# Centring and scaling the rows of four layer norms on GpSimd instead of VectorE

**Profile.** The page is one execution under the profiler, slowest core; times in us unless marked ns, Lnnn a source line. Parts: engine busy times, 40 slices in busy tenths (PEclk is TensorE's granted clock), DMA queues, the critical chain, the costliest instruction groups (busy, mean ns, idle before and its releaser), DMA issues.

```text
span 1123.0 us, 30006 instructions
## 1 busy us (share of the span) xinstructions
PE 1091.1 (97%) x10822; PEld 996.0 (89%) x10822; DVE 822.3 (73%) x2448; ACT 722.4 (64%) x2194; POOL 291.1 (26%) x396
## 2 busy tenths in 40 slices
PE   7999999999999999999999999999999999999886
PEld 6998989899898989989898998989899898998765
DVE  3557668787777877778787777878778787877674
ACT  3757485775848577584856748486684857747433
POOL 3102231322313133141313313231331313212231
PEclk8999999999999999999999999999999999999998
DMA  4000000000000000000000000000000000000000
GB/s 155 9 4 9 1 12 4 12 1 13 0 2 10 0 12 0 9 3 2 10 0 12 0 5 8 2 10 0 12 0 2 10 5 5 0 9 1 4 2 5
DMA packets 14154, 10.14 MB, mean 9 GB/s; under 512 B 3616, under 2 KB 13856, under 8 KB 13984
## 3 DMA queue, kind: packets, MB, share of 16 engines
q1 hardware_dynamic: 14112, 9.57, 2.8%
HBM read 8.52 MB, written 1.05 MB: 9 GB/s over the span
## 4 chain that ended last, share of the span: by engine, by line
PE 87%; DVE 8%; ACT 2%; issue 2%; POOL 1%; DMA 0%; DVEq 0%; POOLq 0%
PE core_bank L595 24%; PE core_bank L597 24%; PE layer_bank L607 7%; PE pre_bank L671 5%; PE layer_bank L739 3%; PE layer_bank L847 3%; PE pre_bank L647 3%; PE layer_bank L860 3%; PE layer_bank L751 2%; PE layer_bank L757 2%; PE layer_bank L829 2%; DVE F L1050 2%; PE pre_bank L816 1%; PE layer_bank L732 1%; DVE negmax L1081 1%
## 5 line engine op out<-in xcount | busy, mean ns | idle before, releaser
L597 PEld LDWEIGHTS core_bank<-F,EE 128*128 128x128 f32 x2560 | 314.1, 192 | 53.2 <-issue 30.5
L597 PE MATMUL core_bank<-F,EE 128*128 128x128 f32 x2560 | 340.5, 277 | 3.9 <-DVE F L1050 3.9
L595 PE MATMUL core_bank<-E_work 128*128 128x128 f32 x2048 | 269.6, 277 | 0.5 <-DVE F L1050 0.5
L595 PEld LDWEIGHTS core_bank<-E_work 128*128 128x128 f32 x2048 | 247.0, 192 | 4.8 <-issue 4.1
L922 ACT ACTIVATE EE<-core_bank 128x512 f32<-128x512 f32 x320 | 184.7, 604 | 60.7 <-PE core_bank L595 59.5
L1050 DVE SCALAR_TENSOR_TENSOR F<-E_work,core_bank 128x512 f32<-128x512 f32 x256 | 170.4, 676 | 66.4 <-ACT EE L922 64.3
L926 ACT ACTIVATE E_work<-core_bank 128x512 f32<-128x512 f32 x256 | 152.5, 606 | 50.8 <-PE core_bank L597 49.1
L1371 POOL TENSOR_TENSOR A<-A,rinv 128x512 f32<-128x512 f32 x64 | 66.7, 1042 | 230.3 <-DVE rinv L1086 230.1
L926 ACT ACTIVATE E_last<-core_bank 128x512 f32<-128x512 f32 x64 | 38.2, 597 | 114.8 <-PE core_bank L597 113.0
L932 ACT ACTIVATE P<-S,negmax 128x128 f32<-128x128 f32 x240 | 93.2, 397 | 1.5 <-DVE negmax L1292 1.5
L1349 POOL TENSOR_TENSOR rstd_q<-mv_q,const_eps 128x1 f32<-128x1 f32 x15 | 2.9, 192 | 309.9 <-DVE mv_q L1058 309.9
(11 more groups left out here) (263 smaller groups left out, 2062.8 us busy)
## 6 DMA issues: line engine op xcount, KB each, us to landing
packed<-weights_dram SPq DMA_DIRECT2D x1, 3577.0 KB, 13.7
x_pre<-x_dram SPq DMA_DIRECT2D x16, 64.0 KB, 1.7
ctxT_pre<-ctxT_dram SPq DMA_DIRECT2D x16, 64.0 KB, 1.7
x_post<-x_dram SPq DMA_DIRECT2D x16, 64.0 KB, 1.9
ctxT_post<-ctxT_dram SPq DMA_DIRECT2D x15, 64.0 KB, 1.8
out_dram<-x SPq DMA_DIRECT2D x15, 64.0 KB, 1.5
packed<-weights_dram SPq DMA_DIRECT2D x1, 387.0 KB, 3.2
mask_post<-mask_dram SPq DMA_DIRECT2D x15, 16.0 KB, 1.7
```

The source lines that it names most:

```text
L595: last = mm(out, src[:, hd, :], src[:, hd, :], start=True, stop=True)
L597: last = mm(out, EE[:, hd, :], F[:, hd, :], start=True, stop=True)
```

**Starting point.**

- time, median of 3 runs: 1124.64 us (1122.3 to 1125.61)
- profiled execution: 1124.78 us, its span 1123.0 us
- granted TensorE clock, mean: 0.993
- TensorE busy: 1091.1 us (97%)
- VectorE busy: 822.3 us (73%)
- ScalarE busy: 722.4 us (64%)
- GpSimd busy: 291.1 us (26%)
- chain that ended last: PE 87%, DVE 8%, ACT 2%, issue 2%, POOL 1%

**Computes.**

```
x = x + L0_xattn(layernorm(x), ctx)      # Nystroem attention, 16 heads; 6 rounds of an
                                         #   iterative inverse of a 128x128 matrix per head
x = x + L0_ffn(layernorm(x))             # 16 experts of 64, grouped top-4, and shared ones
x = x + L1_xattn(layernorm(x), ctx, mask)# 16 heads, masked softmax
x = x + L1_ffn(layernorm(x))             # 8 experts of 128, top-2, and a shared one
# layernorm(x) = (x - mean) * (var + 1e-5) ** -0.5, per row of 128
```

**Patch.** The one VectorE instruction that centres and scales the rows of a norm is removed at all four norms. GpSimd, which already computes the root, subtracts the mean between its addition and its power, and multiplies by the root after it. The tables of places are drawn up anew for all engines, for the turn in the middle, the head and the last turn.

```diff
@@ VectorE
-            def norm_apply(x, m, rs, out, rstd_sem, xn_sem, n):
-                dve.wait_ge(rstd_sem, n)
-                v.scalar_tensor_tensor(out=out[:], in0=x[:], scalar=m[:, 0:1], in1=rs[:, 1:2].broadcast_to([P, P]),
-                                       op0=ALU.subtract, op1=ALU.mult).then_inc(xn_sem, 1)
...
-                if h in at["before.norm"]:
-                    norm_apply(x_pre, mv_pre, rstd_pre, xn_pre, pre_rstd_ready, pre_xn_ready, p + 1)
...
-                if h in at["finish.norm"]:
-                    norm_apply(x1, mv[0], rstd[0], xn[0], rstd_ready[0], xn_ready[0], p + 1)
...
-                if h in at["second.norm"]:
-                    norm_apply(m.x2, m.mv_q, m.rstd_q, m.xn_q, q_rstd_ready, q_xn_ready, p + 1)
...
-                if h in at["second.norm3"]:
-                    norm_apply(m.x3, mv[k], rstd[k], xn[k], rstd_ready[1], xn_ready[1], p + 1)
@@ GpSimd
-            def inverse_root(m, rs, var_sem, veps_sem, rstd_sem, n):
+            def normalise_rows(x, m, rs, out, var_sem, veps_sem, rstd_sem, xn_sem, n):
 
                 pool.wait_ge(var_sem, n)
                 g_.tensor_tensor(rs[:, 0:1], m[:, 1:2], const_eps[:], ALU.add).then_inc(veps_sem, 1)
+                g_.tensor_tensor(out[:], x[:], m[:, 0:1].broadcast_to([P, P]), ALU.subtract)
                 pool.wait_ge(veps_sem, n)
                 g_.tensor_tensor(rs[:, 1:2], rs[:, 0:1], const_mhalf[:], ALU.pow).then_inc(rstd_sem, 1)
+                pool.wait_ge(rstd_sem, n)
+                g_.tensor_tensor(out[:], out[:], rs[:, 1:2].broadcast_to([P, P]), ALU.mult).then_inc(xn_sem, 1)
@@ one of the tables of places (TensorE, the turn in the middle); the others are redrawn likewise
         PE_AT = {
-            "core.Av_turned": (5,), "before.x_T": (15,), "before.qkv": (17,), "before.scores": (23,),
-            "before.A_T": (46, 48, 52, 59,), "before.colsum_T": (65,), "before.scale": (68,),
-            "before.gram": (71, 72, 73, 74, 77, 79,), "finish.u_E": (2, 5, 14, 18,), "finish.u_turned": (4, 10, 17,),
-            "finish.out": (21,), "finish.xn_T": (26,), "finish.logits": (31,), "finish.up_gate": (39, 52,),
-            "finish.up_linear": (45, 57,), "finish.up_shared": (63,), "finish.hidden_T": (70, 73, 74,),
-            "finish.down": (78,), "second.x_T": (4,), "second.qkv": (5,), "second.scores": (8,),
-            "second.P_T": (36, 39, 42, 45,), "second.P_v": (48,), "second.out": (49,), "second.xn_T": (61,),
-            "second.logits": (68,), "second.up": (69, 70, 71,), "second.down": (74, 77, 78,),
+            "core.Av_turned": (5,), "before.x_T": (12,), "before.qkv": (15,), "before.scores": (23,),
+            "before.A_T": (46, 51, 52, 57,), "before.colsum_T": (69,), "before.scale": (73,),
+            "before.gram": (73, 74, 75, 76, 77, 79,), "finish.u_E": (1, 5, 9, 20,), "finish.u_turned": (3, 8, 11,),
+            "finish.out": (23,), "finish.xn_T": (27,), "finish.logits": (33,), "finish.up_gate": (39, 47,),
+            "finish.up_linear": (43, 56,), "finish.up_shared": (60,), "finish.hidden_T": (73, 75, 77,),
+            "finish.down": (79,), "second.x_T": (3,), "second.qkv": (5,), "second.scores": (9,),
+            "second.P_T": (33, 39, 40, 42,), "second.P_v": (48,), "second.out": (50,), "second.xn_T": (57,),
+            "second.logits": (59,), "second.up": (60, 61, 62,), "second.down": (75, 77, 79,),
         }
```

More of the change, by code:

```diff
@@ L347, in build @@
-            "second.P_T": (38, 39, 41, 43,), "second.P_v": (44,), "second.xn_T": (61,), "second.gate_exp": (68,),
-            "second.relu": (68, 69, 70,),
+            "core.AvT": (7,), "core.Av_kept": (55,), "before.x_T": (10,), "before.q_k": (16,),
+            "before.exp": (28, 34, 40, 46,), "before.A_T": (49, 51, 55, 56,), "finish.u_E": (0, 6, 9,),
+            "finish.xn_T": (27,), "finish.gate_exp": (39,), "finish.tanh": (39, 47, 58,),
+            "finish.hidden_T": (71, 72, 76,), "second.x_T": (1,), "second.k": (4,), "second.exp": (10, 19, 20, 23,),
@@ L349, in build @@
+            "second.P_T": (38, 39, 40, 44,), "second.P_v": (48,), "second.xn_T": (55,), "second.gate_exp": (58,),
+            "second.relu": (58, 59, 69,),
         }
         DVE_AT = {
-            "before.norm_stats": (4,), "before.norm": (9,), "before.v": (14,), "before.max": (22, 29, 30, 31,),
-            "before.inverse_sum": (34, 37, 41, 50,), "before.colsum": (57, 59, 60, 62,), "before.colmax": (64,),
-            "before.scale": (67,), "before.E_first": (68, 69, 71, 75, 78, 79,), "finish.u_turned": (0, 8, 13,),
@@ L354, in build @@
[L354 to L358, removed]
@@ L359, in build @@
-            "second.logits": (66,), "second.gate": (66,), "second.hidden": (67, 68, 69,), "second.weigh": (77, 78,),
-            "second.sum": (78,), "second.x4": (78,),
+            "before.norm_stats": (4,), "before.v": (16,), "before.max": (23, 29, 30, 31,),
+            "before.inverse_sum": (32, 33, 44, 52,), "before.colsum": (52, 54, 59, 62,), "before.colmax": (68,),
+            "before.scale": (71,), "before.E_first": (73, 74, 75, 76, 78, 79,), "finish.u_turned": (0, 5, 16,),
+            "finish.X": (18,), "finish.x1": (19,), "finish.logits": (34,), "finish.swish": (40, 49, 64,),
@@ new lines, in build @@
+            "finish.linear": (46, 58,), "finish.linear_shared": (64,), "finish.gate_groups": (42,),
+            "finish.gate_experts": (47,), "finish.x2": (79,), "second.norm_stats": (0,), "second.q_v": (1,),
+            "second.copy": (9, 13, 15, 16,), "second.max": (13, 15, 16, 17,), "second.inverse_sum": (19, 22, 23, 29,),
+            "second.x3": (48,), "second.logits": (59,), "second.gate": (59,), "second.hidden": (63, 69, 74,),
+            "second.weigh": (75, 78,), "second.sum": (78,), "second.x4": (79,),
@@ L361, in build @@
         }
         POOL_AT = {
[L363 to L366, removed]
+            "second.root_bo": (35,), "second.mask_k": (36,), "before.mask_k": (41,),
+            "second.normalise": (46, 59, 62, 68,), "before.normalise": (65, 66, 68, 75,), "finish.x_bo": (42,),
@@ L367, in build @@
+            "finish.root": (53,), "finish.combine": (76, 79,), "second.root3": (70,), "second.fill": (35,),
+            "before.root": (41,),
         }
@@ L369, in build @@
             "before": {
-                "before.x_T": (53,), "before.qkv": (75,), "before.scores": (80,), "before.A_T": (112, 121, 182, 232,),
-                "before.gram": (232, 233, 234, 235, 236, 237,), "before.colsum_T": (233,), "before.scale": (235,),
+                "before.x_T": (70,), "before.qkv": (83,), "before.scores": (83,), "before.A_T": (117, 118, 125, 135,),
+                "before.gram": (166, 218, 219, 235, 237, 238,), "before.colsum_T": (209,), "before.scale": (220,),
             },
             "warm": {
-                "warm.pulse": (10, 36, 43, 49, 50, 51, 52, 53, 55, 83, 107, 109, 110, 111, 121, 139, 163, 176, 178, 179, 210, 211, 212, 213,),
+                "warm.pulse": (30, 46, 48, 50, 52, 58, 84, 88, 100, 102, 106, 107, 108, 116, 117, 119, 120, 124, 152, 153, 154, 222, 223, 224,),
             },
@@ L379, in build @@
             "before": {
-                "before.x_T": (148,), "before.q_k": (234,), "before.exp": (234, 235, 236, 237,),
-                "before.A_T": (236, 237, 238, 239,),
+                "before.x_T": (199,), "before.q_k": (199,), "before.exp": (203, 229, 231, 237,),
+                "before.A_T": (233, 237, 238, 239,),
             },
@@ L385, in build @@
             "before": {
[L386 to L389, removed]
+                "before.norm_stats": (222,), "before.v": (223,), "before.max": (227, 228, 229, 230,),
+                "before.inverse_sum": (229, 230, 231, 232,), "before.colsum": (231, 232, 233, 234,),
+                "before.colmax": (234,), "before.scale": (234,), "before.E_first": (234, 235, 236, 237, 238, 239,),
             },
@@ L393, in build @@
             "before": {
-                "before.root": (212,), "before.mask_k": (223,), "before.normalise": (223, 224, 227, 228,),
+                "before.root": (210,), "before.mask_k": (229,), "before.normalise": (233, 234, 235, 236,),
             },
@@ L398, in build @@
             "second0": {
-                "second.x_T": (2,), "second.qkv": (5,), "second.scores": (9,), "second.P_T": (37, 44, 49, 52,),
+                "second.x_T": (4,), "second.qkv": (5,), "second.scores": (8,), "second.P_T": (39, 42, 46, 47,),
                 "second.P_v": (55,), "second.out": (56,), "second.xn_T": (62,), "second.logits": (63,),
-                "second.up": (63, 67, 69,), "second.down": (97, 100, 114,),
+                "second.up": (64, 65, 66,), "second.down": (82, 90, 92,),
@@ L402, in build @@
             },
             "finish0": {
[L404 to L407, removed]
+                "finish.u_E": (3, 6, 14, 26,), "finish.u_turned": (4, 8, 19,), "finish.out": (29,),
```

(103 more changed lines are left out.)

2 lines of the change are left out of this document (1 added, 1 removed).

**Forecast.** TensorE was taken to bound the kernel. Longer chains (+2.0 us) against less VectorE queueing (-0.8), shorter waits for F (-0.7) and re-spaced placements (-0.8) summed to -0.3 us: 1124.3 us expected, within 1119.5 and 1128.5.

**After the run.** New time over old: 0.9965, so close to no change.

| | before | after |
|---|---|---|
| time, median of 10 runs | 1124.49 us (1122.3 to 1126.02) | 1120.86 us (1119.88 to 1121.18) |
| ratio, with its 95% interval | | 0.9965 (0.9955 to 0.9975) |
| profiled execution, its span | 1124.78, 1123.0 us | 1120.05, 1118.3 us |
| VectorE / GpSimd busy | 822.3 / 291.1 us | 804.5 / 334.6 us |
| first product of line 597 (591 after) starts | 31.4 us | 31.0 us |

The kernel became 0.35% faster. The three last rows of the table cut the span into head, middle and tail. Of the 4.7 us between the spans 0.4 lie in the head, 3.7 in the middle (1014.2 us against 1010.5) and 0.6 in the tail. Only the middle's share is clear: a second profiled execution of the changed kernel gave 31.1, 1010.6 and 77.6 us, a tail 0.8 us longer than the first one's.

The account below looks back on a forecast made before the run.

Parts of the forecast that it names:

- TensorE bounds the kernel, and the middle holds only 2.7 us of idle time in 540: Middle stretch: TensorE busy 537.30 of 540.00 us, so cheaper VectorE work could win only a few us.
- The removed passes take 342 to 534 ns each: All four norms: the change takes 64 passes off VectorE, each said to last 342 to 534 ns.
- Part of the 3.9 us that TensorE waits for F, about -0.7 us: Squares on TensorE waiting for F: part of their 3.9 us would go, about -0.7 us.
- 0.3 to 0.5 us more for each norm's chain: Each norm, from addition to handover: 1.2 to 1.4 us becomes 1.7 us, longer by 0.3 to 0.5 us.
- Five such chains, once at the start and some four times in the tail, make +2.0 us: Start and tail, where nothing hides a norm's longer chain: +2.0 us in all; hidden in the middle.
- VectorE passes that no longer queue in the tail, about -0.8 us: Crowded VectorE stretch of the tail: the removed passes no longer queue there, about -0.8 us.
- The re-spaced places fill some of the tail, about -0.8 us: Tail: the re-spaced placements may fill some of its idle time, about -0.8 us.
- The rival: Second layer's transpose: TensorE waits some 0.4 us in each of 14 batches, 1130 us; slower by over 0.3% had 0.20.

**Why the prediction was right on the range and wrong on where the gain is.**

The main cause of the measured 0.35% is one VectorE instruction per turn. In the kernel before, the pass that centres and scales the rows of the second norm ran into a multiplication of GpSimd (it scales P, the softmax weights of the second layer), took 0.90 us instead of 0.34, and made a group of F late for TensorE. F is a matrix of the iterative inverse, which VectorE makes group by group. Moving the rows to GpSimd removed the collision, since the two are then in one queue. This alone shortens the turn of the middle by 0.52 us, from 66.31 to 65.79. The redrawn tables of the middle gave 0.34 us of that back, and 66.13 us is what the change shows.

This is shown from both sides. With nothing moved, and only GpSimd's multiplication made to wait until the pass was over, the kernel took 1117.89 us against 1123.86: a wait more, and 6.0 us less. In the changed kernel, giving that one norm back to VectorE brought the pass to 1.12 us, the wait for F back, and the time to 1132.78 us. It was neither the work taken off VectorE nor the tables. With the second norm alone moved the time was 1117.29 us, and with all four moved under the old tables 1118.47 us.

The stretch from the first to the last product that takes F fell from 1014.2 us to 1010.5, and that adds up: 13 turns of 0.52 us are -6.8, 12 turns of 0.34 are +4.1, and the redrawn tables of the last turn give about -1 (1007.6 us with all four norms moved and the old tables, 1006.5 with the old tables in the middle alone).

The Trainium skill says of this, in "SBUF — State Buffer", section "Who interferes with whom", that a VectorE instruction with two SBUF inputs contends with a GpSimd instruction that reads SBUF. The traces agree: the pass reads x and, spread over the row, the root, both in SBUF. It ended 0.15 us after GpSimd's instruction in both collisions, at 614.26 against 614.11 us and at 619.03 against 618.88. The F passes, with one input in PSUM, stayed between 652 and 691 ns all through the kernel before. The 116 of them that ran beside a GpSimd instruction on SBUF tiles for 0.3 us or more averaged 0.677 us, the 160 that met none 0.679.

Point by point:

- **TensorE bounds the kernel, and the middle holds only 2.7 us of idle time in 540.** The first half is right, the second failed as a bound. The middle, from the first to the last product that takes F, took 1014.2 us, and 1007.4 with one wait put on GpSimd, so 6.8 us were to be had. The record of TensorE's wait says 0.25 us, because the recorded end of a product lies beyond the start of the next. The four records from 614.65 us on are given 0.61 us; in a dense stretch (20 of them from 610.66 to 612.89 us, in the kernel with the wait on GpSimd) four take 0.45 us from start to start. So the gap up to 615.51 us cost 0.41 us, not 0.25. Another 0.10 us lie behind it: the second product started 0.21 us after the first, where 0.11 is usual. Together that is the 0.52 us of the turn.
- **The removed passes take 342 to 534 ns each.** This is the step that failed, and it hid the cause. The rows of the first and the third norm were read; those of the second norm, 0.90 us in 13 turns, were not. The 534 ns of the third norm are a held pass too: in the tail it ran from 1088.06 to 1088.60 us, beside an addition of GpSimd from 1087.99 to 1088.45.
- **Part of the 3.9 us that TensorE waits for F, about -0.7 us.** The right line, and the term that was mis-sized. All 13 waits of the middle went, and they were worth 6.8 us of span.
- **0.3 to 0.5 us more for each norm's chain.** The last norm took 1.26 us from its addition to the transpose's weight load before (1109.03 to 1110.29) and 1.58 after (1104.65 to 1106.23), so +0.32. For the third norm in the tail, whose pass had been held, it was only +0.14 (1.44 to 1.58). The steps from start to start were 0.14, 0.36, 0.63 and 0.45 us, where 0.27, 0.43, 0.55 and 0.45 were assumed.
- **Five such chains, once at the start and some four times in the tail, make +2.0 us.** With all four norms moved and the old tables kept, the head grew by 1.2 us and the tail by 0.7. The total is near, but that is luck: only 0.3 us of the head's 1.2 are the chain, the rest came from products that TensorE ran slower behind it, and 0.7 us in the tail is no more than two executions of one kernel differ by (76.8 and 77.6 us).
- **VectorE passes that no longer queue in the tail, about -0.8 us.** No run shows this term. The tail was 1.3 us shorter with the second norm alone moved (76.1 us against 77.4), and 0.7 longer with all four moved under the old tables.
- **The re-spaced places fill some of the tail, about -0.8 us.** With all four norms moved, the redrawn tables of head and last turn brought the head from 32.6 us to 31.1 and the tail from 78.1 to 76.5; by the medians, each beside its own runs of the kernel before, the gain is about 2 us. What was not foreseen is that the tables of the middle cost 4.0 to 4.5 us: with the old ones put back into the changed kernel it took 1115.99 us, beside 1120.47.
- **The rival: TensorE may wait for the third norm's transpose in each turn, 1130 us.** It did not. The changed kernel shows one such wait, of 0.4 us, in the tail. The redrawn tables did cost time in each turn, but at another place: at the projection of the next batch, where ScalarE's copy of the transposed rows now came late.

The sum was -0.3 us and the measured difference -3.6. The outcome most favoured, within 0.3%, with a chance of 0.60, did not come; faster by over 0.3%, which came, had 0.20. The range held by luck: a large gain that was missed and a large cost that was missed lie on opposite sides. Without that cost the kernel took 1115.99 us, below the range's 1119.5.

**What to carry to other kernels.**

Where two engines work side by side, look at the durations of one instruction at each of its places, not at its mean: a pass that takes 0.90 us at one place and 0.34 at another has met something, and the cure may be to put the other engine's instruction off by under a microsecond rather than to move work. The recorded idle time of the bounding engine may understate what a wait costs, as it did here with 0.25 us for 0.52; take the period of the loop for the size. The engine that a view names for a wait is worth a check against the timeline: here a wait put down to VectorE's copy ended with ScalarE's. And when a change comes with a redrawn schedule, time the two apart, since here the middle's schedule gave back two thirds of what the move gained in each turn.

**What the runs showed of the hardware.**

- A VectorE pass over 128x128 with both inputs in SBUF took 0.34 us alone, 0.90 us when GpSimd's 1.04 us multiplication had started 0.29 us ahead, and 1.12 us when that had started 0.07 us ahead. Each time it ended 0.15 us after GpSimd's. Where the pass began first it was not held: at the fourth norm, at 637.92 us, GpSimd's multiplication of the hidden values started 0.16 us after it, and the pass took 0.34 us.
- A VectorE pass over 128x512 with one input in PSUM was not held by GpSimd: 0.677 us on average beside a GpSimd instruction on SBUF tiles, 0.679 us without one.
- GpSimd's subtraction and multiplication over 128x128 with one column spread over the row took 0.40 us; its additions of two full tiles took 0.41 and 0.46 us.
- Independent instructions in GpSimd's queue overlap a little in the records: the subtraction starts 0.14 us after the addition ahead of it, which is given 0.19 us, and the power that doesn't need the subtraction starts 0.36 us after it. With these overlaps two passes and a power cost the chain only 0.3 us more than a power and one pass (1.58 us against 1.26).
- After a wait, TensorE's second 128x128 product started 0.21 us after the first; in a dense stretch it is 0.11 us from start to start.
